# A post-norm block on one core: the first attention layer rewritten, inverse roots by logarithm and exponential

### Which function is being tuned?

```python
y = num / (den + 1e-12)                # num = weights @ v (head 64 wide), den = sum of weights
x = layernorm(x + y @ Wo.T)
for i in range(6):                     # 16 heads of 64, windows of 32 with one window of look-back
    h = shift_tokens(x)
    q, k, v = split(h @ Wqkv[i]); q = l2norm(q) * qs; k = l2norm(k) * ks   # then rotary with scales
    x = window_attention(q, k, v) @ Wo[i] + x
    h = layernorm(shift_tokens(x)) * g + b
    x = (a * gelu(gate)) @ W2[i] + b2[i] + x       # a, gate = split(h @ W1[i] + b1[i])
out = layernorm(x1 + x)                # x1: what the first layer norm gave
```

### What does the change do?

In the first attention, the weights become the moving operand and the values (64 columns per head) the stationary one, so that the outputs come out transposed, two heads on the two halves of the partitions. The denominators of all 16 heads are summed by products with a constant that selects (`pick_sets`, 32 columns stationary, four strips of output partitions), get a bias on ScalarE and one reciprocal, and are spread over the partitions by a second constant (`pick_rows`). Keys are projected twice, with odd or even heads zeroed, so that scores contract over 32 rows. The transposition into `state` moves into the turns. Constants come in more and differently ordered transfers; layer 0's weights go to their place without a copy by ScalarE. In the six layers the inverse roots come from exp(-0.5 ln v) on ScalarE and one Newton step on VectorE, the two function tables are loaded by hand, and the orders of all engines begin at another place of the turn, with some jobs swapped.

```diff
+PE0_JOBS = [("B0", 6), ("S3", 4), ("B1", 0), ("S4", 2), ("V0", 6), ("S5", 0), ("V1", 4), ("D0", 6), ("S6", 0),
+            ("z", 7), ("S7", 2), ("T", 4), ("W", 5), ("D1", 6), ("D2", 6), ("K", 4), ("D3", 6), ("Q", 2), ("A0", 0),
+            ("S0", 4), ("S1", 6), ("A1", 2), ("S2", 0)]
...
+PE_JOBS = [("AV1", 2), ("S0", 6), ("q1", 2), ("qT1", 4), ("kT1", 0), ("F2", 7), ("F1", 6), ("S1", 4), ("F0", 3),
+           ("k1", 0), ("M0", 2), ("Y", 7), ("M1", 2), ("V0", 4), ("PT0", 0), ("xf", 7), ("V1", 2), ("AV0", 0),
+           ("PT1", 2), ("q0", 4), ("xnT", 0), ("qT0", 6), ("k0", 0), ("kT0", 6)]
...
+def first_turns(eng, body):
+    for it in range(TURNS0):
+        body(Turn(it))
...
-            sp.dma_start(x_state[:], x.rearrange("(t p) d -> p t d", p=P)).then_inc(x_in, 16)
+            x_tiles = x.rearrange("(t p) d -> p t d", p=P)
+            sp.dma_start(x_state[:, 0:TPS, :], x_tiles[:, 0:TPS, :]).then_inc(x_in, 16)
             sp.dma_start(ident[:], c_ident).then_inc(const_in, 16)
-            sp.dma_start(causal, c_causal).then_inc(const_in, 16)
-
-            sp.wait_ge(const_zero, 1)
-            sp.dma_start(wq0_sb[:, :, 0:FEAT], wq0.rearrange("p (h f) -> p h f", f=FEAT)).then_inc(w0_in, 16)
-            sp.dma_start(wk0_sb[:, :, 0:FEAT], wk0.rearrange("p (h f) -> p h f", f=FEAT)).then_inc(w0_in, 16)
-            sp.dma_start(wv0_sb, wv0).then_inc(w0_in, 16)
-            sp.dma_start(wo0_sb, wo0).then_inc(w0_in, 16)
-            sp.dma_start(mask_f, c_mask).then_inc(const_in, 16)
-            sp.dma_start(rot[:], c_rot).then_inc(const_in, 16)
+            sp.dma_start(wq0_sb, wq0).then_inc(wq_in, 16)
+            sp.dma_start(wk0_sb, wk0).then_inc(wq_in, 16)
+            sp.dma_start(pick, c_pick).then_inc(pick_in, 16)
+            sp.dma_start(wv0_sb, wv0).then_inc(wv_in, 16)
+            sp.dma_start(mask_f, c_mask).then_inc(mask_in, 16)
+            sp.dma_start(x_state[:, TPS:TILES, :], x_tiles[:, TPS:TILES, :]).then_inc(x_rest, 16)
+            sp.dma_start(wo0_sb, wo0).then_inc(wo_in, 16)
+            sp.dma_start(rot[:], c_rot).then_inc(mask_in, 16)
...
-            load_layer(0)
+            sp.dma_start(cur[:, 0:C_V], weights[0][:, 0:C_V]).then_inc(stage_in, 16)
+            sp.dma_start(cur[:, C_V:C_ALL], weights[0][:, C_V:C_SC]).then_inc(stage_in, 16)
+            sp.dma_start(stage[:, C_SC:C_STAGE], scales[0].partition_broadcast(P)).then_inc(stage_in, 16)
...
+                    elif kind == "K":
+                        pe.wait_ge(made["ez"], upto(i))
+                        if start:
+                            pe.wait_ge(wq_in, 32)
+                        for v in range(2):
+                            for g in range(2):
+                                c = (2 * v + g) * SEQ
+                                last = nc.tensor.matmul(pair[:, c:c + SEQ], wk0_sb[:, v, g * P:(g + 1) * P], xT0,
+                                                        start=True, stop=True)
...
+                        g, v = n // 4, (n // 2) % 2
+                        for keys in range(TPS):
+                            for a in range(2):
+                                c = 2 * (n % 2) + a
+                                r = slice(c * WINDOW, (c + 1) * WINDOW)
+                                at = a * BANK + keys * SEQ
+                                last = nc.tensor.matmul(pair[:, at:at + SEQ - keys * P], k0[r, v, g, keys * P:(keys + 1) * P],
+                                                        q0[r, g, keys * P:SEQ], start=True, stop=True)
+                    elif kind == "D":
+                        pe.wait_ge(made["p"], upto0(f"p{2 * n + 1}", i))
+                        for keys in range(TPS):
+                            for c in range(4):
+                                r = slice(c * WINDOW, (c + 1) * WINDOW)
+                                w = p0(2 * n + c // 2)[:, c % 2, keys * SEQ:keys * P + SEQ]
+                                last = nc.tensor.matmul(ps[r, keys * P:SEQ], pick_sets[:, n, :], w,
+                                                        start=(n == 0 and keys == 0), stop=(n == 3 and keys == 1),
+                                                        skip_group_check=True)
+                    elif kind == "A":
+                        pe.wait_ge(made["p"], upto0(f"p{4 * n + 3}", i))
+                        if n == 0:
+                            pe.wait_ge(made["eV0"], upto(i))
+                            pe.wait_ge(made["eV1"], upto(i))
+                        for c in range(4):
+                            for keys in range(TPS):
+                                for g in range(2):
+                                    h = 8 * n + 2 * c + g
+                                    w = p0(4 * n + 2 * g + c // 2)[:, c % 2, keys * SEQ:keys * P + SEQ]
+                                    last = nc.tensor.matmul(pair[g * HD:(g + 1) * HD, c * SEQ + keys * P:(c + 1) * SEQ],
+                                                            v0[:, keys, h * HD:(h + 1) * HD], w,
+                                                            start=(keys == 0), stop=(keys == 1), skip_group_check=True)
+                    elif kind == "B":
+                        pe.wait_ge(made["rec"], upto(i))
+                        for c in (0, 2, 1, 3):
+                            r = slice(c // 2 * HALF, (c // 2 + 1) * HALF)
+                            last = nc.tensor.matmul(pair[:, c * SEQ:(c + 1) * SEQ], pick_rows[r, n, c % 2, :], rden0[r, :],
                                                     start=True, stop=True)
-                    elif name == "AV":
-
-                        if k == 0:
-                            pe.wait_ge(L0D["V"].sem, L0D["V"].at(b, 1))
-                        pe.wait_ge(l0_p.sem, l0_p.at(b, 2 * k + 1))
-                        for i in range(4):
-                            h = 4 * k + i
-                            pr = p0[:, (h // 2) % 4, h % 2, :]
-                            c = i * (HD + 1)
-                            nc.tensor.matmul(ps[:, c:c + HD + 1], pr[:, 0:P], v0[:, 0, h, :], start=True, stop=True)
-                            nc.tensor.matmul(ps[:, BANK + c:BANK + c + HD + 1], pr[:, P:SEQ], v0[:, 0, h, :],
-                                             start=True, stop=False)
-                            last = nc.tensor.matmul(ps[:, BANK + c:BANK + c + HD + 1], pr[:, SEQ:SEQ + P], v0[:, 1, h, :],
-                                                    start=False, stop=True)
-                    elif name == "OT":
-                        if k == 0:
-                            pe.wait_ge(L0D["AV"].sem, L0D["AV"].at(b, 3))
-                        last = transposes(ps, [o0[:, k, c * P:(c + 1) * P] for c in range(NPAIR)])
-                    elif name == "Wo":
-                        pe.wait_ge(L0D["OT"].sem, L0D["OT"].at(b, 1))
+                    elif kind == "W":
+                        pe.wait_ge(made["mu0"], upto(i))
+                        pe.wait_ge(made["mu1"], upto(i))
+                        if start:
+                            pe.wait_ge(wo_in, 16)
                         for t in range(TPS):
-                            for c in range(NPAIR):
-                                last = nc.tensor.matmul(ps[:, t * DIM:(t + 1) * DIM], oT0[:, c, t * P:(t + 1) * P],
-                                                        wo0_sb[:, c, :], start=(c == 0), stop=(c == NPAIR - 1))
-                    last.then_inc(L0R[name].sem, 1)
+                            for m in range(NPAIR):
+                                last = nc.tensor.matmul(ps[:, t * DIM:(t + 1) * DIM], oT0[:, m, t * P:(t + 1) * P],
+                                                        wo0_sb[:, m, :], start=(m == 0), stop=(m == NPAIR - 1))
+                    elif kind == "T":
+                        pe.wait_ge(made["ln"], upto(i))
+                        last = transposes(ps, [xn[:, t, :] for t in range(TPS)])
+                    last.then_inc(made[series(name)], 1)
...
-            for s in range(SEQS):
-                if s >= 2:
-                    pe.wait_ge(state_made, s - 1)
-                transposes(psum[:, s % 2, :], [x1[:, s * TPS + t, :] for t in range(TPS)]).then_inc(turned, 1)
-            pe.wait_ge(state_made, SEQS)
...
+                    if step.on("eD"):
+                        i = step.instance("eD")
+                        act.wait_ge(made["D"], upto0("D3", i))
+                        act.wait_ge(made["rec"], upto(i - 1))
+                        nc.scalar.activation(den0, banks[:, BANK0_OF["D3"], 0:SEQ], ACT.Identity, bias=den_eps[:])\
+                            .then_inc(made["eD"], 1)
...
+                def guesses():
+
+                    if step.on("lnex", INSTANCES + LN_LAG):
+                        i = step.instance("lnex")
+                        act.wait_ge(done["cl"], upto(i))
+                        act.wait_ge(done["chain"], upto(i - 1))
+                        nc.scalar.activation(logs[:], sc[:], ACT.Ln).then_inc(done["ln"], 1)
```

(150 more changed lines are left out.)

383 lines of the change are left out of this document (231 added, 152 removed), and 18 rows, old and new, of tables (AGE, AGE0).

### What does the profiler show before the change?

The page is one execution under the profiler, slowest core; times in us unless marked ns, Lnnn a source line. Parts: engine busy times, 40 slices in busy tenths (PEclk is TensorE's granted clock), DMA queues, the critical chain, the costliest instruction groups (busy, mean ns, idle before and its releaser), DMA issues.

```text
span 2015.5 us, 76372 instructions
## 1 busy us (share of the span) xinstructions
PE 1861.2 (92%) x32736; PEld 1382.0 (69%) x32736; DVE 1461.9 (73%) x2569; ACT 1123.1 (56%) x1294; POOL 1261.2 (63%) x724
## 2 busy tenths in 40 slices
PE   5999986798999999999999999999999999999984
PEld 4887873466667776767776677776777767777763
DVE  2445445776788787788787878787878777878764
ACT  2333322455566666666666666666666666666651
POOL 0000003867678787778787777877787877787840
PEclk8899987999999999999999999999999999999996
DMA  3000001113322224222242222322221412121310
GB/s 116 1 0 0 0 1 30 50 42 91 84 57 60 58 60 113 60 58 60 59 114 64 54 60 58 106 67 61 57 68 49 129 44 68 50 74 44 78 41 22
DMA packets 70192, 116.29 MB, mean 58 GB/s; under 512 B 18384, under 2 KB 21584, under 8 KB 68560
## 3 DMA queue, kind: packets, MB, share of 16 engines
q1 hardware_dynamic: 70096, 115.20, 21.4%
HBM read 19.72 MB, written 1.05 MB: 10 GB/s over the span
## 4 chain that ended last, share of the span: by engine, by line
PE 60%; issue 10%; POOL 7%; DVE 3%; ACT 3%; POOLq 0%; ACTq 0%; DVEq 0%
PE psum L470 21%; PE psum L349 8%; PE psum L516 7%; PE psum L491 7%; PE psum L528 6%; PE psum L510 5%; POOL t L1061 5%; PE psum L534 3%; ACT v_sb L607 2%; PE psum L482 1%; POOL xs L1033 1%; POOL t L1040 1%; ACT sq L597 0%; DVE prob L920 0%; DVE t L884 0%
## 5 line engine op out<-in xcount | busy, mean ns | idle before, releaser
L470 PE MATMUL psum<-cur,xs 128*128 128x512 f32 x1152 | 568.2, 617 | 25.6 <-ACT v_sb L607 9.0
L1040 POOL TENSOR_TENSOR t<-t 128x1024 f32<-128x1024 f32 x192 | 452.0, 2365 | 8.0 <-DVE t L886 8.0
L1061 POOL TENSOR_TENSOR t<-t,nrm 128x1024 f32<-128x1024 f32 x192 | 363.8, 1917 | 125.3 <-DVE shift L909 125.3
L884 DVE TENSOR_TENSOR t<-psum,rot_l 128x1024 f32<-128x1024 f32 x192 | 233.8, 1218 | 175.2 <-ACT sq L597 146.1
L597 ACT ACTIVATE sq<-psum 128x1024 f32<-128x1024 f32 x192 | 197.3, 1028 | 283.1 <-PE psum L470 283.1
L470 PEld LDWEIGHTS psum<-cur,xs 128*128 128x128 f32 x1152 | 199.3, 193 | 195.4 <-issue 165.2
L1050 POOL TENSOR_TENSOR sums<-sq 128x512 f32<-128x512 f32 x192 | 245.0, 1276 | 130.3 <-ACT sq L597 130.3
L349 PEld LDWEIGHTS psum<-ident,t 128*128 128x128 f32 x1664 | 189.6, 143 | 94.9 <-issue 92.5
L1033 POOL TENSOR_TENSOR xs<-state,one 128x256 f32<-128x256 f32 x48 | 30.2, 630 | 342.5 <-DVE state L857 324.4
L1067 POOL TENSOR_TENSOR prob<-prob,rden 128x1024 f32<-128x1024 f32 x96 | 182.7, 1903 | 93.3 <-DVE rden L930 93.3
L349 PE MATMUL psum<-ident,t 128*128 128x128 f32 x1664 | 211.1, 276 | 31.8 <-POOL t L1061 30.5
(11 more groups left out here) (107 smaller groups left out, 2829.1 us busy)
## 6 DMA issues: line engine op xcount, KB each, us to landing
v<-v_sb SPq DMA_DIRECT2D x576, 128.0 KB, 2.3
v<-v_sb SPq DMA_DIRECT2D x288, 64.0 KB, 2.0
stage<-weights SPq DMA_DIRECT2D x6, 1561.5 KB, 8.7
stage<-weights SPq DMA_DIRECT2D x6, 1024.0 KB, 5.2
out<-x_state SPq DMA_DIRECT2D x2, 512.0 KB, 3.2
stage<-scales SPq DMA_DIRECT2D x6, 128.0 KB, 9.5
cur<-wv SPq DMA_DIRECT2D x1, 512.0 KB, 5.3
cur<-wo SPq DMA_DIRECT2D x1, 512.0 KB, 5.3
```

Source lines behind the costliest of these rows:

```text
L470: last = nc.tensor.matmul(pair[:, c:c + BANK], xs[:, n * P:(n + 1) * P], cur[:, at + c:at + c + BANK], start=True, stop=True)
L884: nc.vector.tensor_tensor(c1, src.rearrange("p (h d) -> p h d", d=HD), own, ALU.mult)
L1040: nc.gpsimd.tensor_tensor(t1[:, t, half, :], t1[:, t, half, :], t2[:, half, :], ALU.add)\
L1061: nc.gpsimd.tensor_tensor(r, r, n, ALU.mult).then_inc(done[name], 1)
```

### How fast was the old version?

| | before |
|---|---|
| time, median of 3 | 2006.1 us (2005.8 to 2011.14) |
| the profiled execution | 2017.58 us, span 2015.5 us, mean granted clock 0.967 |
| TensorE busy (weight loads) | 1861.2 us, 92% (1382.0 us, 69%) |
| VectorE busy | 1461.9 us, 73% |
| ScalarE busy | 1123.1 us, 56% |
| GpSimd busy | 1261.2 us, 63% |
| chain that ended last | PE 60%, issue 10%, POOL 7%, DVE 3%, ACT 3% |

### What did the forecast say?

TensorE was taken to set the pace in the first stage and to be busy 388 of 400 us in the six layers; 2006 - 44 - 18 - 8 = 1936 us, range 1895 to 1978.

### Did it help?

The kernel now needs 5.6% less time.

The changed kernel takes 1895.54 us (median of 4, 1894.27 to 1897.65) where the kernel before took 2008.62 us in the same comparison. The ratio is 0.9435, with a 95% interval of 0.9409 to 0.9460: faster by 113 us. The profiled execution has a span of 1892.3 us against 2015.5 us. That is 123.2 us less, 10 more than the medians say: the profiled execution of the kernel before took 2017.58 us, 9 us over the median, at a mean granted clock of 0.967. Other executions of that kernel took from 2003.3 us at 0.972 to 2015.5 us at 0.966.

What follows compares the result with a forecast made beforehand.

Steps and rivals of the forecast that it cites:

- TensorE sets the pace of the first stage: Rewritten first attention: TensorE busy 38.1 of 40 us at full clock, so the stage gains what TensorE's work loses.
- products in different column strips overlap although they use all 128 rows: First attention: products in different array strips overlap, taken from window attention records lasting 225 ns and costing 0.0125 us.
- 6.5 was said: First attention: value products in two column halves would take 6.5 us a sequence.
- 3.5 was said: First attention: selecting products for the denominators, in four strips, would take 3.5 us a sequence.
- Serial strips as the way to a slower kernel: First attention: strips taking all 128 rows do not overlap, some 6 us more a sequence, about 2030 us; slower given 0.05.
- 10 us for 18.8: First attention, per sequence: new value and selecting products take 10 us, replacing old value products of 18.8 us at most.
- a lump for overlap and waits: First attention: discount for overlap among the old lines and for new waits, leaving 5.5 us gain a sequence.
- The gain of a turn, 5.5 us: First attention: 5.5 us gained a sequence after the discount, 44 us in all.
- 18 us for a folded-in pass, a start on fewer transfers and a hand-over on fewer copies: Around the first stage: folding in the pass that turned eight results, fewer transfers and copies, save about 18 us more.
- 8 us for the layers: Six layers: shorter roots on VectorE only shrink waits like 20.3 us in 1200 for GpSimd; 8 us gain.
- the detour over ScalarE: Six layers: taking the roots over ScalarE may give back part of the gain; no separate size given.

### Why the time came out below the forecast

The main cause of the measured outcome is the rewritten first attention: with it alone, orders and roots of the six layers as before and layer 0's weights put straight in place, the kernel takes 1921.5 us of 2009.9, 88 of the 113 us. The new inverse roots bring a further 32 us (1889.6 us in the old orders). The new orders add nothing that can be shown (1895.5 us). The forecast was 1936 us, with 1895 to 1978 as the range; the measured 1895.5 us is half a microsecond inside its lower end, and that it lies inside is luck. The gain was put at 70 us where it is 113: 62 for the first stage where 88 came, 8 for the six layers where the roots alone brought 32.

- **That TensorE sets the pace of the first stage: right.** It is busy all of 120 to 160 us after the change, and the turn (one sequence of the first stage) fell with its work, from 32.7 to 27.75 us at full clock.
- **That products in different column strips overlap although they use all 128 rows: right.** The forecast took it from the windowed attention's small products, which use 64 rows, so it was a transfer and not a reading. After the change a value product's record costs 27.35/312 = 0.088 us, 5.6 us for the 64 of a turn where 6.5 was said; with the products of one half put in a row it costs 38.57/256 = 0.151 us, the turn goes to 31.8 us and the kernel to 1929.7 us. The selection's records cost 0.051 us, 3.2 us for 64 where 3.5 was said; leaving 48 of 64 out freed 2.4 us of TensorE's time. The Trainium skill, in "TensorE: Matmul & The Clock Gate", section "Why this matters for your kernels", states that small products put at different output partitions land in distinct column groups and run concurrently, with a factor of 2.38 measured for three tiles of 32 columns. The traces here agree in kind: with two halves the factor is 0.151/0.088 = 1.7.
- **Serial strips as the way to a slower kernel: ruled out** by the same two runs. Even with the value products of one half in a row the kernel stays 80 us faster than the one before, so that overlap was worth 34 us and did not by itself decide the sign.
- **"10 us for 18.8" in a turn: mis-sized, and hidden by a discount.** The 18.8 us, called an upper bound, added three lines of value products whose records overlap one another. In two turns at full clock of the kernel before (77.28 to 142.72 us) the products that read `t` hold TensorE for 26.49 us, 3.9 of them for transposes; that leaves 11.3 us a turn for the values (rows below). After the change values, selection and spreading take 5.6 + 3.2 + 2.3 = 11.1 us. So the new form of these products alone gained about 0.2 us a turn. Of the 5.0 us that the turn lost, 1.1 is TensorE's idle time (busy 31.59 of 32.72 us before, all of 27.75 after), and 3.6 come from the scores, the output transposes and the projections, which the forecast had at 4 to 5. It took off a lump for overlap and waits, worked out from no row, and so came near the right turn; that is luck. The windows and the group that this rests on, all of the kernel before: the products that read `t` (length, busy us of TensorE, clock, DMA share, GB/s), the transposes among them, and all engines:

```profile
77.28:142.72 65.44, 26.49 (x224) 1.00 0.00 1
L349 PE MATMUL psum<-ident,t 128*128 128x128 f32 x32 | 3.9, 276 | 0.0
77.28:142.72 65.44, 63.18 (x470) 52.79 (x469) 31.79 (x82) 24.94 (x31) 0.00 (x0) 1.00 0.00 1
```

- **The gain of a turn, 5.5 us: nearly right, but not all that the stage had to give.** At full clock it is 32.72 - 27.75 = 4.97 us, 40 us for eight sequences. The term was 44. What it left out is the kernel before at half clock: from 40 to 60 us of its span the granted clock is 0.50 with TensorE busy in all of it, and again from 290 to 310 us; the turn in the first stretch took 39.7 us. The profile's clock rows had shown this (0.73 over 40 to 80 us), and the sum passed over it. The four parts of the stage's gain are 14.2 us of earlier start, 45.0 us over the turns, 22.4 us in the drain (from the last transposed input to the last residual addition) and 6.3 us of hand-over. Some 28 us of them are neither turn length at full clock nor start nor hand-over (88.0 - 39.8 - 14.2 - 6.3). Below full clock one turn of the kernel before took 7.0 us more and two others 1.6 and 1.7 us, 10 of the 28 us; the split of the rest between clock and a shorter drain was not tested. An upper bound for the clock, as an estimate: up to GpSimd's first work for the six layers its mean was 0.90 over 325 us before and 0.99 over 237 us after, 32 less 2, so at most 30 us.
- **18 us for a folded-in pass, a start on fewer transfers and a hand-over on fewer copies: about right.** Start and hand-over measure 14.2 + 6.3 = 20.5 us. Holding the start back until all was loaded cost 9.2 us at the end of the stage and 17 us in the kernel.
- **8 us for the layers: mis-sized by a factor of four.** In the profiled executions the six layers and the end behind them gained 27.9 + 7.3 = 35.2 us; by the times, new roots and orders together are worth 26 us (1921.5 to 1895.5 us) and the roots alone 32. The forecast read rightly that shorter roots can only shrink waits like TensorE's 0.56 us a turn for GpSimd, and then gave back most of it to the detour over ScalarE. Nothing was given back: from the clamp of the sums, its first step, to the end of the layer norm's shift, its last, the chain takes 2.9 us (787.48 to 790.42 us) where it took 4.5 us (792.87 to 797.36 us), with 0.9 us of waiting for ScalarE in it. In the old orders that wait went whole, and the steady turn from 32.75 to 32.21 us. That is 26 us over 48 turns, of 32 us measured; where ScalarE loads its function tables changed with it and was not separated.
- **The new orders: not separated from the roots in the forecast.** With old roots they cost 26 us (1947.9 against 1921.5 us). With new roots they trade: the first six turns take 186.4 us against 198.8, but the other 41 take 1356.4 us against 1335.7. Their steady turn is shorter (31.9 us against 32.2), and eight turns with a layer's change in them are longer (266.4 us against 261.2). There TensorE waits for what depends on late roots and late evictions. Its waits in the changed kernel, 500 to 1700 us, each about once a layer:

```profile
PE psum L393 <- ACT xn L861: 9.8, 4, 2.5
PE psum L603 <- ACT pT L786: 8.3, 4, 2.3
PE psum L393 <- POOL t L1300: 3.6, 4, 0.9
PE psum L563 <- ACT xnT L875: 2.5, 5, 0.5
```

### What carries over to other kernels?

Where a small product leaves columns of the array unused, put neighbours in different column strips and let them alternate: the order of the loops alone was worth 34 us here. Before busy times of several lines are added into a price, see whether the lines overlap: here 18.8 us were 11.3. A chain of small steps off the busiest engine was worth the wait that it left on that engine (0.54 us a turn gained, 0.56 us waited), so look for that wait by name and multiply it by the turns before discounting it. When several things are changed in one go, time the corners: one part (the new orders) added nothing that could be shown, and with the old roots it cost 26 us.

### What did the hardware show that was not expected?

- The clock fell to half while TensorE was busy 9.33 of 10 us and then 10.00 of 10 us (30 to 60 us of the kernel before), in one core's program; in the changed kernel it stayed at 1.00 in the same stage, also with the start held back by 11 us. Why it fell is open; no run here isolates it.
- The clamp of the 68 sums (maximum, then addition) takes VectorE 0.95 us in the middle of 50 cases on 128x68, where a product of the same shape takes 0.23 us. It is now the longest step of the chain of roots, and not a slow step but a held one: in the steady turns it ends 0.08 to 0.09 us behind GpSimd's product of the probabilities, however early it starts, and where no GpSimd instruction runs beside it, it takes 0.23 us too. The changed kernel's timelines of GpSimd and VectorE, held and free:

```profile
786.61 1.90 POOL L1306 TENSOR_TENSOR prob<-prob,rden 128x1024 f32<-128x1024 f32 x1 [0.96 <-DVE rden L1142]
787.48 1.12 DVE L1106 SCALAR_TENSOR_TENSOR sc<-ss,eps 128x68 f32<-128x68 f32 x1
...
753.96 0.23 DVE L1106 SCALAR_TENSOR_TENSOR sc<-ss,eps 128x68 f32<-128x68 f32 x1
```

These rows show when the clamp is held and not why; no run here moves it or GpSimd's product.

- VectorE's reciprocal of 128x256 takes 1.75 us, more than its product of 128x1024 with an operand in PSUM (1.23 us).
